# The third norm's product of mean and reciprocal deviation on DVE instead of POOL

## What was changed

POOL makes only the power; DVE makes the product of it and the negated mean, in the place behind the ranking's `r_max` and `r_diff`. A semaphore `ln3_pow` passes the power from POOL to DVE, and `ln3_rstd`, for which ScalarE waits, is now raised by DVE.

```diff
+        ln3_pow = sem("ln3_pow")
...
                 if within(r, NB):
-                    rsqrt(Own(pool, own["pool3"], 1, r, pool_passed), ln3_stats, r + 1,
-                          veps3[:, par, :], nmean1[:, r * J:(r + 1) * J], rstd3[:, par, :], nbias3[:, par, :], ln3_rstd, J)
+                    pool.wait_ge(ln3_stats, r + 1)
+                    pool.sem_inc(pool_passed, 1)
+                    g.tensor_tensor(rstd3[:, par, :], veps3[:, par, :], mhalf[:, 0:J], ALU.pow).then_inc(ln3_pow, 1)
                 if within(d, NB):
                     scatter(1, (q4 - 2) % 4)
...
+                def third_bias():
+                    dve.wait_ge(ln3_pow, r + 1)
+                    wait(dve, xf_ready, r - 1)
+                    v.tensor_tensor(nbias3[:, rp, :], nmean1[:, r * J:(r + 1) * J], rstd3[:, rp, :], ALU.mult)\
+                     .then_inc(ln3_rstd, 1)
...
-                        (has_b, m_cnt, m_wkv, m_y), (has_c, r_max, r_diff), (has_m, m_bprev),
+                        (has_b, m_cnt, m_wkv, m_y), (has_c, r_max, r_diff), (has_r, third_bias), (has_m, m_bprev),
                         (has_c, r_cand, r_best, r_one, r_rest, r_rmax), (has_m, m_ekv),
```

More of the change, by code:

```diff
@@ L309, in build @@
         fstats, frstd, fn_ready, res_ready = sem("fstats"), sem("frstd"), sem("fn_ready"), sem("res_ready")
-        own = {k: sem("own_" + k) for k in ("stats1", "ln3", "mix", "route", "place", "table", "pool1", "pool3",
+        own = {k: sem("own_" + k) for k in ("stats1", "ln3", "mix", "route", "place", "table", "pool1",
                                             "acc", "poolf")}
```

## The program it belongs to

```python
x = x + layernorm(attn(layernorm(x)))          # norm 1, attention, norm 2
x = x + layernorm(ffn(layernorm(x)))           # norm 3, experts, last norm

def layernorm(x, eps=1e-05):
    return (x - mean(x)) / sqrt(var(x) + eps)

# attn: r, k, v from x mixed with its neighbour, a decaying scan over the tokens, a product with Wo
# ffn: the two best of 8 experts of each token, weighted by softmax, and 8 shared experts
logits = flat @ gate_W.T
probs = softmax(logits)
top_v, top_i = top_k(probs, 2)
out_e = (silu(flat @ w1_e) * (flat @ w3_e)) @ w2_e
```

## The kernel as it stood

| what | value |
| --- | --- |
| median of 3 runs | 819.09 us (813.84 to 821.7) |
| profiled execution | 817.34 us |
| span of its profile | 815.4 us |
| TensorE busy (matmul) | 675.7 us, 83% |
| DVE busy | 483.2 us, 59% |
| POOL busy | 454.4 us, 56% |
| ScalarE busy | 370.2 us, 45% |

### Its profile

How to read it: one execution, slowest core, us unless ns; L and a number is a source line. 1 busy time by engine, 2 the same in 40 slices (tenths; PEclk the granted TensorE clock), 3 DMA queues, 4 the chain that set the end, 5 groups by cost and what they waited for, 6 DMA issues and landing times.

```text
span 815.4 us, 16099 instructions
## 1 busy us (share of the span) xinstructions
PE 675.7 (83%) x4587; PEld 577.4 (71%) x4587; DVE 483.2 (59%) x1683; ACT 370.2 (45%) x954; POOL 454.4 (56%) x483
## 2 busy tenths in 40 slices
PE   5686556678655559999899899999899989999992
PEld 2343323344334459999899899999899978888881
DVE  5999697897885524444444444444444435666663
ACT  4664546666533214444344344444344425544452
POOL 3247878878887715666555556666565542222321
PEclk9998778988875759999999999999999999999997
DMA  9124412293112382224886862122712123334331
GB/s 272 50 97 144 155 36 79 85 383 127 56 67 81 119 290 61 53 58 146 282 299 237 303 238 56 52 56 75 275 54 54 45 79 112 121 103 115 108 108 42
DMA packets 82237, 105.54 MB, mean 129 GB/s; under 512 B 16247, under 2 KB 66187, under 8 KB 78746
## 3 DMA queue, kind: packets, MB, share of 16 engines
q1 hardware_dynamic: 63040, 51.58, 20.7%
q0 software_dynamic: 19136, 53.56, 19.1%
q10 hardware_dynamic: 26, 0.01, 0.0%
HBM read 126.78 MB, written 38.99 MB: 203 GB/s over the span
## 4 chain that ended last, share of the span: by engine, by line
PE 51%; POOL 17%; issue 11%; DVE 9%; DMA 9%; ACT 2%; SPq 0%; POOLq 0%; ACTq 0%; DVEq 0%
PE bank L892 13%; POOL xs_rows L532 11%; PE bank L789 10%; PE bank L790 10%; PE bank L791 9%; PE bank L806 6%; DMA w13h<-expert_weights,wcol 5%; POOL rstd L513 3%; DMA w13l<-expert_weights,wcol 2%; PE bank L909 2%; POOL rstd L548 1%; POOL ys_rows L583 1%; DVE st L951 1%; PE bank L815 1%; PE bank L816 1%
## 5 line engine op out<-in xcount | busy, mean ns | idle before, releaser
L583 POOL DMA_INDIRECT ys_rows<-raw,yrow x142 | 141.5, 997 | 133.4 <-ACT raw L733 106.6
L532 POOL DMA_INDIRECT xs_rows<-xf,idx x128 | 136.7, 1068 | 41.4 <-issue 37.9
L717 ACT ACTIVATE xT<-bank 128x512 f32<-128x512 f32 x142 | 85.1, 599 | 76.4 <-PE bank L791 72.1
L733 ACT ACTIVATE raw<-bank,ygate 128x128 f32<-128x128 f32 x142 | 44.4, 364 | 114.4 <-PE bank L892 114.4
L1248 DVE TENSOR_TENSOR th<-bank,xT 128x512 f32<-128x512 f32 x72 | 49.8, 692 | 78.3 <-PE bank L791 78.0
L1248 DVE TENSOR_TENSOR ekcnt<-bank,xT 128x512 f32<-128x512 f32 x70 | 48.4, 691 | 78.7 <-PE bank L791 78.4
L789 PE MATMUL bank<-xsTh,w13h 128*128 128x256 f32 x288 | 86.4, 300 | 9.2 <-DMA w13h<-expert_weights,wcol 8.1
L513 POOL TENSOR_TENSOR rstd<-veps,mhalf 128x4 f32<-128x4 f32 (+2 forms) x39 | 48.5, 1243 | 73.4 <-DVE nmean L1335 54.2
L789 PE MATMUL bank<-xsTh,w13l 128*128 128x256 f32 x280 | 82.4, 294 | 2.9 <-DMA w13l<-expert_weights,wcol 2.7
L790 PE MATMUL bank<-xsTl,w13h 128*128 128x256 f32 x288 | 82.7, 287 | 0.0
L791 PE MATMUL bank<-xsTh,w13h 128*128 128x256 f32 x288 | 82.6, 287 | 0.0
(11 more groups left out here) (173 smaller groups left out, 1660.0 us busy)
## 6 DMA issues: line engine op xcount, KB each, us to landing
xf<-xs_rows SPq DMA_DIRECT2D x71, 132.0 KB, 2.2
stage<-ys_rows SPq DMA_DIRECT2D x16, 512.0 KB, 4.3
x_all<-in_L_attn_x_dram SPq DMA_DIRECT2D x16, 256.0 KB, 5.2
stage<-in_L_ffn_w_e_dram SPq DMA_DIRECT2D x4, 1024.0 KB, 8.5
xfT_batches<-xfT SPq DMA_DIRECT2D x16, 256.0 KB, 2.0
expert_weights<-w13h SPq DMA_DIRECT2D x1, 4096.0 KB, 14.6
expert_weights<-w13l SPq DMA_DIRECT2D x1, 4096.0 KB, 26.8
xfT<-xfT_batches SPq DMA_DIRECT2D x16, 256.0 KB, 2.6
```

The lines of the kernel that those rows point to most:

```text
L532: pool.indirect_dma_start(xs_d[:, :], bass.IndirectOffsetOnAxis(ap=idx[:, q, k * J + j:k * J + j + 1], axis=0), xf[:, q, j, :], None).then ...
L583: pool.indirect_dma_start(ys_d[:, :], bass.IndirectOffsetOnAxis(ap=yrow[:, at, j:j + 1], axis=0), ys[:, at % 2, j * D:(j + 1) * D], None, ...
L717: s.activation(sg[n], ps_g[n][:, :], ACT.Silu).then_inc(silu_ready, 1)
```

## Forecast, written ahead of the run

The mixing stage's chain of waits was taken to run over POOL in ten of sixteen steps, over DVE in six. 6.5 us gained less 1.8 us gave 4.7 us, taken as 4 us: 815 us, range 809.5 to 820.5 us.

## Measured

The kernel now needs 0.55% more time.

The kernel became slower by half a per cent: 822.02 us (median of 20 runs, 815.81 to 825.9) against 816.07 us before (median of 20, 813.61 to 823.13); the ratio is 1.0055, with a 95% interval of 1.0032 to 1.0079. The prediction took 4 us off 819.09 us, the median of the three runs known then; off 816.07 us they would have given 812 us. So a gain of 4 us was forecast and a loss came, 6 us by the medians and 4.5 us by the ratio, and the higher base hid about 3 us of the miss. The profiled execution took 821.81 us, its span is 819.8 us.

The account below looks back on a forecast made before the run.

Parts of the forecast that it names:

- 6.5 us gained on POOL: Mixing stage: ten POOL-bound steps each give back about 0.65 us once product and wait leave POOL.
- 1.8 us put on DVE: Six DVE-bound mixing steps: 0.2 us each for the added operation, plus 0.6 us standing in the one at 176 us.
- DVE and POOL share the mixing's chain: First 285 us: the chain of waits goes over POOL in ten of sixteen steps, over DVE in six.
- the gap behind the power shrinks from 0.85 to 0.20 us: POOL, third norm: without the product, the next scatter follows the power by 0.20 us, not 0.85 us.
- A POOL-bound step gives back 0.65 us, ten give 6.5: Mixing on POOL: dropping the product and its wait saves about 0.65 us per step, 6.5 us in ten.
- The row numbers are ready about half a microsecond before POOL wants them: Mixing, DVE to POOL: about half a microsecond of slack; waits for them likely take only a little of 4.7 us.
- In the steady steps it costs nothing, since the power is done before the second ranking operation: DVE, steady mixing steps: power done at 191.43 us, ranking ends at 192.37 us, so the added 0.2 us operation is free.
- The strongest way to the other side: In-order DVE meets an unfinished power in most steps, delaying ranking and scatter: 0.8 us in sixteen steps, less 6.5, gives 825 us.

## Afterwards

### Why the prediction was wrong

The forecast was 815 us: 6.5 us gained on POOL, less 1.8 us put on DVE, of which 4 us were taken off the time before. Measured were 822.02 us, against 816.07 us before.

The main cause of the loss: in the change, the end of POOL's power lets go both DVE's scan `Bprev` and POOL's next scatter, DVE gets there 0.08 us ahead, and the scatter, which gets nowhere until the scan with its two inputs in SBUF is nearly over, takes 1.97 us and not 1.03. That happens in eight of sixteen steps. Three runs show it:

- With the second input of both scans and of one product in PSUM and everything else as it was, the scatter at the same place took 1.03 us, and the change gained 2.9 us (810.21 against 813.09 us).
- With the product moved behind the scan the scatter took 1.19 us, and the loss of 0.55% was down to 0.13%, with an interval from -0.12 to 0.39%.
- With the product left out on both engines but DVE's wait for the power kept, the scan came only 0.04 us ahead, the scatter was held in one step alone (elsewhere such scatters took 1.03 us), and the mixing (from the second norm's first power to the first weight fetch) was 252.0 us, no longer than the 252.7 us without the wait: waiting without a held scatter cost nothing there.

The third of these runs leaves something open, too. Its whole time was 821.98 us, against 816.01 us without the wait, and in its one trace the excess lies behind the mixing, in the experts. No run shows why.

Of the loss of the change, about 4.5 us by the ratio (interval 2.6 to 6.4 us), the mixing accounts for 2.2 us by the traces and 2.8 us by the runs with most of the experts cut off. The spans of the two profiled executions differ by 4.4 us, of which 0.8 us lie ahead of the mixing and 1.4 us behind it. So the traces place about half of the loss in the mixing; whether the rest belongs to the change stays open.

Point by point:

- That DVE and POOL share the mixing's chain, and that the gap behind the power shrinks from 0.85 to 0.20 us, was right.
- "A POOL-bound step gives back 0.65 us, ten give 6.5": this step failed. With the product left out on both engines the mixing became 2.9 us shorter, and the whole time did not change measurably. Two things took the rest back. A shorter gap starts the next scatter earlier, while DVE still runs its two-input operation `y` (1.31 us for it) or, further on, just behind the start of the other scan, `Aprev` (1.89 us); the 128 scatters took 139.5 us and not 136.7. And POOL, being earlier, waited for DVE's row numbers: in four steps the next scatter came 0.66 to 0.98 us behind the second norm's power, where it had been 0.35 or 0.36 us. In the kernel before, the product on POOL took such a hold on itself (0.49 us where 0.20 is its length), and the scatter behind it then came 0.01 us behind the start of `Bprev` and got past, in 1.03 us.
- "The row numbers are ready about half a microsecond before POOL wants them": that slack was not there. They were ready that long before POOL's power ended (0.47 us in the step at 197 us), but the scatter that uses them never began less than 0.83 us behind them, so that in six steps POOL already waited for them in the kernel before. These six steps were not bound by POOL alone.
- "In the steady steps it costs nothing, since the power is done before the second ranking operation": this failed too. With POOL and DVE moved against each other, DVE waits for the power in every second step there (0.61 us), and the scan leaves together with the scatter. Against the kernel with the product left out, product and wait together made the mixing 5.1 us longer (257.8 against 252.7 us); they were put at 1.8 us.
- The strongest way to the other side, DVE meeting an unfinished power in most steps, named the right wait, and was given as one case among others. It had the wrong way from there to the end: not a later ranking (the scatters that waited for row numbers came 0.65 to 0.99 us behind the power with DVE's wait and 0.66 to 0.98 us without it), but a held scatter. With the second inputs in PSUM, DVE waited for the power about as long in all, 10.4 us against 10.8, and the change was a gain.

The sum behind the forecast was therefore 6.5 - 1.8 where the mixing showed 2.9 - 5.1.

The Trainium skill has a rule for this in its page "SBUF — State Buffer", section "Who interferes with whom": a DVE instruction with two SBUF inputs and a GpSimd instruction that reads SBUF exclude each other, and the one that starts first wins. The traces agree in that order decides (0.08 us behind the scan: 1.97 us) and in that an input in PSUM frees POOL (1.03 us). Where the scatter got past, though, they show no exclusion: the scan beside a whole scatter of 1.03 us took 1.26 to 1.30 us, against 1.21 us alone. The same section of the Trainium skill holds, as an inference, that generating a DMA's descriptors on GpSimd is not touched by such an operation; here indirect scatters were held by it, so for them the measurement decides. That it is their reading of the row numbers from SBUF which is held was not tried.

### What to carry to other kernels

Before work is moved off an engine, look at what its next operation will then run beside: POOL's time is only saved if what follows does not start inside a long DVE operation with two SBUF inputs, and does not then wait for that engine's results. A wait that makes two engines leave at the same event also fixes which of them comes first at what they share, so put a short wait behind the long operation, not ahead of it. Where the long operation can take one input from PSUM, the question goes away: that edit alone took 4 us off the kernel before, if with another attention computed.

### What the runs showed of the hardware

- The hold is decided within a few hundredths of a microsecond. In the traces with both inputs of the scans in SBUF, scatters that began 0.01 to 0.04 us behind the start of `Bprev` took 1.03 to 1.04 us, and the scan 1.26 to 1.30 us in place of 1.21; those that began 0.06 to 0.09 us behind it took 1.97 to 2.00 us. Behind `Aprev` the turn came sooner, at 0.03 us: scatters at 0.03 to 0.10 us took 1.88 to 1.95 us (two such in the kernel before, at 143.06 and 171.71 us), and only three, at 0.025 to 0.027 us, got past in 0.96 us.
- So scan and scatter run side by side for about a microsecond once the scatter has begun. That only the scatter's start needs what the scan holds is the likely reading, not a tested one.
- It holds POOL's arithmetic as well as its scatters: a 128x4 product of 0.20 us took 1.14 us when it started 0.06 us behind the scan.
- The first scatter of a batch did not begin less than 0.83 us behind the end of the DVE operation that made its row numbers, in any of the traces. From 128 to 255 us, wherever it came later than 0.20 us behind POOL's operation ahead of it, it stood at 0.83 us, but for one step in some of the traces, at 1.14 or 1.15 us. In the profile this wait has no name.
